# Attention stage: the order of GpSimd's work, two value buffers, and where the second norm's factor is applied

## The diff under test

Three things in the attention phase, and one in the update phase that makes the second possible.

- GpSimd's add of tick k waits until VectorE has finished the scan of tick k (`bn_done`), and since the next scale stands behind the add, so does it. The first two scales are done by VectorE.
- The weighted triangle is gone: VectorE multiplies the scores by the fixed `decay`. The factor `rho` is multiplied into the rows in the update phase by GpSimd, in four quarters, written to a DRAM tensor `normed_rows` and read back by the attention phase in place of the raw rows. So that `rho` is there early, the norms' statistics, roots and reciprocals are done in four quarters within the update's loop.
- The value rows `at_vr` have two buffers, so the copy out of PSUM waits for the add of one tick earlier than before.

```diff
...
@@ -1409,6 +1413,8 @@
         rawx, rawy, rawe = sb("rawx", [P, 2, 2, D]), sb("rawy", [P, 2, 2, D]), sb("rawe", [D, 2, P])
         mid = sb("mid", [P, 2, 4])
         st, w, eps = sb("st", [T, B, 6]), sb("w", [T, 7, B]), sb("eps", [T, B])
+        rho, le = sb("rho", [T, B]), sb("le", [T, 2, B // 4, D])
+        le_out = (s.le_out0, s.le_out1)
         dxt, ones = sb("dxt", [P, 2 * P]), sb("ones", [P, 32])
         rt, us, sg, sm, cf = sb("rt", [B, T]), sb("us", [B, T]), sb("sg", [B, T]), sb("sm", [B, T]), sb("cf", [B, 2, T])
         pt = ctx.enter_context(nc.psum_tensor("up_t", [P, 2, CH], F32))
@@ -1480,7 +1486,7 @@
                     sums(i - 1)
                 products(i)
             sums(n - 1)
-            pe.wait_ge(s.scale_ready, 1)
+            pe.wait_ge(s.scale_ready, 4)
             pe.wait_ge(s.sp_ready, n // 2)
             nc.tensor.transpose(pr[:, 0, 0:T], w[:, 5, :], W["eye"][0:T, 0:T]).then_inc(s.scale_turned, 1)
 
@@ -1501,6 +1507,12 @@
                 at_least(act, s.fy_done, i - 1)
                 nc.scalar.copy(et[:, i % 2, :], pt[:, i % 2, 0:CT]).then_inc(s.vt_ready, 1)
 
+            def root(k):
+
+                part = quarters[k // 2]
+                act.wait_ge(s.aggr, k + 1)
+                nc.scalar.activation(w[:, 4, part], w[:, 3 - k % 2, part], ACT.Sqrt).then_inc(s.act_step, 1)
+
             turned_out(0)
             for i in range(n):
                 if i + 1 < n:
@@ -1508,10 +1520,13 @@
                 act.wait_ge(s.fy_done, i + 1)
                 for q in range(2):
                     nc.scalar.activation(tokens_of(i, 0, q), image_pairs(pu[:, 0, q, 0:CT]), ACT.Relu).then_inc(s.u_in0, 1)
-            act.wait_ge(s.aggr, 1)
-            nc.scalar.activation(w[:, 4], w[:, 3], ACT.Sqrt).then_inc(s.act_step, 1)
-            act.wait_ge(s.aggr, 2)
-            nc.scalar.activation(w[:, 4], w[:, 2], ACT.Sqrt).then_inc(s.act_step, 1)
+                if i >= 4 and i % 2 == 0:
+                    root(i // 2 - 2)
+            for k in range(6, 8):
+                root(k)
+            act.wait_ge(s.le_ready, 4)
+            act.dma_start(le_dram[:, quarters[3]], le[:, 1]).then_inc(s.le_out1, 16)
+            act.wait_ge(s.le_out1, 32)
 
         @block.vector
         def _(dve):
@@ -1533,6 +1548,29 @@
             def sums_out(j):
                 dve.wait_ge(s.fx_done, 2 * j + 2)
                 ve.tensor_copy(row[:, j, :], pr[:, j % 2, 0:CT]).then_inc(s.sp_ready, 1)
+
+            def variances(g):
+                wg = w[:, :, quarters[g]]
+                dve.wait_ge(s.bn_done, B // 4 * (g + 1))
+                norm_statistics(nc, c, st[:, quarters[g]], wg, eps[:, quarters[g]])
+                dve.sem_inc(s.aggr, 1)
+                c.then(ve.tensor_scalar(wg[:, 0], wg[:, 3], EPS, None, ALU.subtract))
+
+            def scales(g):
+                wg = w[:, :, quarters[g]]
+                dve.wait_ge(s.act_step, 2 * g + 1)
+                ve.reciprocal(wg[:, 5], wg[:, 4]).then_inc(s.scale_ready, 1)
+                dve.wait_ge(s.scale_ready, g + 1)
+                c.then(ve.tensor_tensor(wg[:, 1], wg[:, 5], wg[:, 5], ALU.mult))
+                c.then(ve.tensor_tensor(wg[:, 1], wg[:, 1], wg[:, 0], ALU.mult))
+                c.then(ve.tensor_scalar(wg[:, 2], wg[:, 1], EPS, None, ALU.add))
+                dve.sem_inc(s.aggr, 1)
+
+            def ratios(g):
+                wg = w[:, :, quarters[g]]
+                dve.wait_ge(s.act_step, 2 * g + 2)
+                c.then(ve.reciprocal(wg[:, 6], wg[:, 4]))
+                ve.tensor_tensor(rho[:, quarters[g]], wg[:, 5], wg[:, 6], ALU.mult).then_inc(s.rho_ready, 1)
 
             c.then(ve.memset(ones[:, :], 1.0))
             c.then(ve.memset(eps[:, :], EPS))
@@ -1554,24 +1592,17 @@
                     sums_out(i // 2 - 1)
                 if i + 1 < n:
                     stats(i + 1)
-
-            dve.wait_ge(s.bn_done, B)
-            norm_statistics(nc, c, st, w, eps[:, :])
-            dve.sem_inc(s.aggr, 1)
-            c.then(ve.tensor_scalar(w[:, 0], w[:, 3], EPS, None, ALU.subtract))
+                if i % 4 == 3:
+                    variances(i // 4)
+                if i >= 5 and i % 4 == 1:
+                    scales(i // 4 - 1)
+                if i >= 7 and i % 4 == 3:
+                    ratios(i // 4 - 1)
             sums_out(n // 2 - 1)
-            dve.wait_ge(s.act_step, 1)
-            ve.reciprocal(w[:, 5], w[:, 4]).then_inc(s.scale_ready, 1)
-            dve.wait_ge(s.scale_ready, 1)
-            c.then(ve.tensor_tensor(w[:, 1], w[:, 5], w[:, 5], ALU.mult))
-            c.then(ve.tensor_tensor(w[:, 1], w[:, 1], w[:, 0], ALU.mult))
-            c.then(ve.tensor_scalar(w[:, 2], w[:, 1], EPS, None, ALU.add))
-            dve.sem_inc(s.aggr, 1)
+            scales(3)
+            ratios(3)
             dve.wait_ge(s.scale_turned, 1)
             c.then(ve.tensor_copy(rt[:, :], pr[:, 0, 0:T]))
-            dve.wait_ge(s.act_step, 2)
-            c.then(ve.reciprocal(w[:, 6], w[:, 4]))
-            c.then(ve.tensor_tensor(W["rho"][:, :], w[:, 5], w[:, 6], ALU.mult))
 
             dve.wait_ge(s.sums_in, 16)
             c.then(ve.tensor_tensor(us[:, :], us[:, :], rt[:, :], ALU.mult))
@@ -1596,6 +1627,9 @@
                 eng.dma_start(h[0:S, part], h_img.rearrange("n g (t d) -> t (n g) d", d=D)[:, part]).then_inc(rows_in[g], 16)
                 eng.dma_start(h[S:T, part], txt.rearrange("b t d -> t b d")[:, part]).then_inc(rows_in[g], 16)
             loaded = expert_weights(nc, eng, X, d, s.w_in)
+            for g in range(3):
+                eng.wait_ge(s.le_ready, g + 1)
+                eng.dma_start(le_dram[:, quarters[g]], le[:, g % 2]).then_inc(le_out[g % 2], 16)
             eng.wait_ge(s.sp_ready, n // 2)
             rows = usum.rearrange("(j c r h) t -> c h j r t", c=2, r=4, h=2)
             for k in range(2):
@@ -1608,7 +1642,17 @@
             eng.dma_start(coef.rearrange("q b t -> b q t"), cf[:, :, :]).then_inc(s.y_out1, 16)
             eng.wait_ge(s.w_in, loaded)
             eng.wait_ge(s.const_in, 48)
+            eng.wait_ge(s.le_out0, 32)
             eng.wait_ge(s.y_out1, 16)
+
+        @block.gpsimd
+        def _(pool):
+            for g, part in enumerate(quarters):
+                pool.wait_ge(rows_in[g], 32)
+                pool.wait_ge(s.rho_ready, g + 1)
+                if g >= 2:
+                    pool.wait_ge(le_out[g % 2], 16)
+                nc.gpsimd.tensor_tensor(le[:, g % 2], h[:, part], spread_over(rho[:, part], D), ALU.mult).then_inc(s.le_ready, 1)
 
 
 HEAD = 6
@@ -1649,14 +1693,13 @@
         sc = sb("sc", [T, CT])
         lat = sb("lat", [P, 2, HT])
         y = sb("y", [P, 2, CT])
-        vr = sb("vr", [T, NB, D])
+        vr = sb("vr", [T, 2, NB, D])
         e2 = sb("e2", [T, NB, D])
         e2t = sb("e2t", [P, 2, HT])
         le = sb("le", [T, 2, NB, D])
         st = sb("st", [T, 3 * NB, 6])
         w = sb("w", [T, 2, 6, 3 * NB])
         eps = sb("eps", [T, 3 * NB])
-        dk = sb("dk", [T, 2, NB, T])
         ps_s = [ctx.enter_context(nc.psum_tensor(f"at_ps{b}", [P, CH], F32)) for b in range(2)]
         ps_a = ctx.enter_context(nc.psum_tensor("at_pa", [T, CH], F32))
         ps_l = ctx.enter_context(nc.psum_tensor("at_pl", [P, CH], F32))
@@ -1685,7 +1728,7 @@
                         eng.dma_start(cf[:, par, q, :], coef[q].rearrange("(n o b) t -> n o (b t)", o=1, b=NB)[k]
                                       .broadcast_to([P, CT])).then_inc(cf_in[par], 16)
                     at_least(eng, s.fx_done, k - 1)
-                    eng.dma_start(le[:, par], rows_of(k)).then_inc(le_in[par], 16)
+                    eng.dma_start(le[:, par], le_dram[:, bass.ds(NB * k, NB), :]).then_inc(le_in[par], 16)
                 j = k - 3
                 if valid(j):
                     at_least(eng, s.uo_ready, j - 1)
@@ -1707,26 +1750,17 @@
                     xq = W["x"][:, q, bass.ds(CT * j, CT)]
                     gp.tensor_tensor(xq, xq, cf[:, par, 0, :], ALU.mult).then_inc(s.a_ready, 1)
 
-            def weighted(j, par):
-
-                decay = W["decay"][:, :].rearrange("s (o t) -> s o t", o=1).broadcast_to([T, NB, T])
-                at_least(pool, s.s_ready, 2 * (j - 1))
-                gp.tensor_tensor(dk[:, par], decay, spread_over(W["rho"][:, bass.ds(NB * j, NB)], T), ALU.mult).then_inc(s.dk_ready, 1)
-
             def body(k, par, r):
                 if valid(k + 2):
                     scale(k + 2, par, r + 1)
-                    weighted(k + 2, par)
                 j = k - 1
                 if valid(j):
                     pool.wait_ge(h_in[1 - par], 16 * (r + par))
                     pool.wait_ge(s.hq_done, j + 1)
-                    gp.tensor_tensor(hb[:, 1 - par], hb[:, 1 - par], vr[:, :, :], ALU.add).then_inc(s.hq_ready, 1)
-
-            weighted(0, 0)
-            weighted(1, 1)
-            scale(0, 0, 0)
-            scale(1, 1, 0)
+                    if valid(k + 2):
```

(51 more changed lines are left out.)

## The program it belongs to

```python
def step(carry, v_prev):                      # one token of 96, D = 64, n = 256
    x_state, rho = carry
    x_update = relu(v_prev @ Dx.T)
    x_t = 0.97 * x_state + x_update
    x_t = x_t / maximum(sum(abs(x_t), -1), 1e-12)
    a_star = einsum('bdn,bn->bd', rho, x_t)
    y_core = _ln(a_star) @ Dy.T
    y_t = relu(y_core) * relu(x_t)
    v_star = _ln(y_t @ E.T)
    rho_t = 0.97 * rho + _ln(v_prev)[:, :, None] * x_t[:, None, :]
    return (x_t, rho_t), v_star
...
h = concatenate([operator(x), txt], axis=1)   # (128, 96, 64)
h = h + attention(_layernorm(h))              # v_prev is a normed row
h = h + experts(_layernorm(h))                # shared net and 2 of 8 experts
```

## Where the time went without the edit

| | |
|---|---|
| median of 3 runs | 2795.03 us (2794.6 to 2800.79) |
| the profiled execution, its own time | 2794.68 us |
| its span in the profile | 2792.3 us |
| mean granted TensorE clock | 0.926 |
| 2000 to 2240 us: VectorE busy | 220.77 us of 240 |
| same stretch: TensorE busy | 188.52 us |
| same stretch: GpSimd busy | 96.65 us |
| same stretch: ScalarE busy | 105.42 us |
| same stretch: granted clock | 0.88 |

### Its profile

How to read it: one execution, slowest core, us unless ns; L and a number is a source line. 1 busy time by engine, 2 the same in 40 slices (tenths; PEclk the granted TensorE clock), 3 DMA queues, 4 the chain that set the end, 5 groups by cost and what they waited for, 6 DMA issues and landing times. The chain is left out here.

```text
span 2792.3 us, 191356 instructions
## 1 busy us (share of the span) xinstructions
PE 2345.5 (84%) x88271; PEld 1460.2 (52%) x88271; DVE 1976.3 (71%) x3247; ACT 1050.1 (38%) x1793; POOL 536.3 (19%) x635
## 2 busy tenths in 40 slices
PE   5799999887999997799999975867477825899998
PEld 3466666644666664466666641223466622444444
DVE  5688888765888885588888860015699964677776
ACT  3433333252333333433333340002044432677776
POOL 1034422101443220034432100000444300000000
PEclk9799999998999998899999986989689958999999
DMA  3266666517999993389999846992222103688886
GB/s 85 68 152 177 168 156 161 148 52 241 325 320 321 313 308 120 120 276 323 324 313 307 269 143 207 427 294 40 84 84 80 54 21 65 124 144 141 142 143 103
DMA packets 242960, 512.67 MB, mean 184 GB/s; under 512 B 65359, under 2 KB 114831, under 8 KB 222159
## 3 DMA queue, kind: packets, MB, share of 16 engines
q1 hardware_dynamic: 233400, 501.71, 62.6%
q10 hardware_dynamic: 9383, 8.55, 1.4%
HBM read 292.25 MB, written 211.63 MB: 180 GB/s over the span
## 5 line engine op out<-in xcount | busy, mean ns | idle before, releaser
L919 ACT ACTIVATE p_v<-p_ps,k_scale_bias 128x1024 f32<-128x1024 f32 x384 | 441.9, 1200 | 882.8 <-PE p_ps L790 882.8
L900 POOL COPY k_xm<-p_sp 64x288 f32<-64x288 f32 x372 | 259.9, 699 | 1175.8 <-DVE p_sp L323 1159.6
L313 DVE STREAM_TRANSPOSE p_vt<-p_v 128x1024 f32<-128x1024 f32 x384 | 451.3, 1214 | 6.1 <-ACT p_v L919 6.1
L790 PEld LDWEIGHTS p_ps<-k_idfty,p_t 32*64 32x64 f32 x24576 | 292.8, 135 | 179.4 <-issue 179.4
L2162 DVE TENSOR_TENSOR x_ht<-x_ht,x_mask 128x384 f32<-128x384 f32 x512 | 262.9, 555 | 144.3 <-ACT x_ht L2133 113.2
L2133 ACT ACTIVATE x_ht<-x_ph,w_b 128x384 f32<-128x384 f32 x576 | 303.4, 578 | 138.0 <-PE x_ph L2185 138.0
L318 DVE STREAM_TRANSPOSE p_at<-p_ps 128x1024 f32<-128x1024 f32 x192 | 228.5, 1229 | 147.7 <-PE p_ps L291 147.7
L790 PE MATMUL p_ps<-k_idfty,p_t 32*64 32x64 f32 x24576 | 320.5, 237 | 11.5 <-issue 11.5
L799 PEld LDWEIGHTS p_ps<-p_vt 128*32 128x32 f32 x24576 | 221.3, 110 | 97.5 <-issue 97.5
L2185 PE MATMUL x_ph<-x_et,w_w 64*64 64x384 f32 x2304 | 245.6, 490 | 10.9 <-DMA x_et<-expert_inputs 6.5
L2201 PE MATMUL x_pe<-x_ht,w_w 64*64 64x384 f32 x2304 | 244.3, 485 | 11.2 <-DVE x_ht L2162 8.5
(11 more groups left out here) (329 smaller groups left out, 2736.4 us busy)
## 6 DMA issues: line engine op xcount, KB each, us to landing
field<-p_v SPq DMA_DIRECT2D x768, 256.0 KB, 5.6
p_v<-field SPq DMA_DIRECT2D x128, 1024.0 KB
x_mask<-expert_weights SPq DMA_DIRECT2D x32, 1536.0 KB, 14.3
l_v<-field SPq DMA_DIRECT2D x16, 2048.0 KB, 26.8
k_xm<-field SPq DMA_DIRECT2D x12, 2048.0 KB, 28.7
at_cf<-state_coefficients SPq DMA_DIRECT2D x32, 384.0 KB
k_mixw<-field SPq DMA_DIRECT2D x4, 2048.0 KB, 27.2
k_mixw<-in_L_tok_fw_dram SPq DMA_DIRECT2D x48, 144.0 KB, 4.2
```

Source lines behind the costliest of these rows:

```text
L313: return nc.vector.transpose(cols(vt), cols(px.rearrange("p (g m) -> p g m", g=G)))
L790: ins = nc.tensor.matmul(ps[64 * a1:64 * a1 + 64, g, col:col + S], lines, K["idfty"][rows, :], start=False, stop=True, skip_group_check=True)
L900: nc.gpsimd.tensor_copy(view[64 * k:64 * k + 64, :, j, :, G * i:G * i + G], sp[64 * j:64 * j + 64, :, :, 16 * k:16 * k + M1].rearrange("p ...
L919: nc.scalar.activation(field[:, 2 * q:2 * q + 2, CH * half:CH * half + CH], ps[:, e, 2 * q:2 * q + 2, :], ACT.Relu, bias=bias, scale=scale ...
```

## A guess before measuring

VectorE set the attention tick before, TensorE was to set it after. Ticks 37.5 us less, attention start 3 less, update phase 1 to 2 more: 39 us less in sum, 2756 us, range 2743 to 2773.

## Measured

Change in run time: -1.5%.

| | before | after |
|---|---|---|
| median | 2796.63 us (4 runs, 2794.6 to 2800.79) | 2755.07 us (4 runs, 2751.82 to 2757.48) |
| ratio, 95% interval | | 0.9847 (0.9815 to 0.9878) |
| span of the profiled execution | 2792.3 us | 2753.4 us |

A forecast was written before the change was run, and what follows sets the result against it.

The forecast's parts named there:

- the scan is what stretches: Attention phase: VectorE's scan averages 3712 ns against a shortest 1727; the pair should fall from about 7.4 to 3.5 us.
- GpSimd's burst (its add and two scales), moved behind it, costs nothing: Attention phase: GpSimd's burst, started after the scan, falls beside statistics and score products, none of which was long beside GpSimd.
- The tick after: 13.5 us, set by TensorE, 37.5 us less in all: Attention phase: TensorE takes over at 13.5 us a tick, 2.5 less, 15 times, 37.5 us.
- the 4.45 us for the scores on TensorE's path: Attention tick: TensorE's scores counted at 4.45 us, between the first DyT product and a further 4.3 us.
- that work, put at 12.1 us: Attention tick: VectorE's own work was put at 12.1 us, fitting under TensorE's 13.5.
- What the weighing's removal is worth: Attention phase: GpSimd's weighing, 2812 ns each, goes away; counted within the scan pair's fall from about 7.4 to 3.5 us.
- The start of the attention phase, 3 us less: Attention start: two scales on VectorE and a clean scan replace GpSimd's head, estimated 3 us less.
- The update phase, 1 to 2 us more: Update phase: norms in quarters mostly in VectorE's idle time, rows' store ending near the coefficients' own: 1 to 2 us more.

## Afterwards

### Why the prediction came out right, and where its terms were off

The main cause: VectorE's scan no longer runs beside GpSimd's add and scale. The fifteen ticks of the attention phase fell from 241.3 to 188.3 us. With GpSimd's wait for the scan alone taken out again, and all the rest of the change kept, they took 230.3 us and the kernel 2791.68 us, 0.9981 of the kernel before where the whole change gave 0.9847.

- **That the scan is what stretches, and that GpSimd's burst (its add and two scales), moved behind it, costs nothing.** Right. The pair of scans fell from about 7.4 us to 3.4, and VectorE's statistics and score products kept their lengths beside the burst (204 to 209 ns, 541 ns): they have at most one operand in SBUF. The Trainium skill, "SBUF — State Buffer", section "Who interferes with whom", says that a VectorE instruction with two SBUF inputs and a GpSimd instruction that reads SBUF exclude each other, and that whichever issues first goes first. By that rule, the trace agrees: with the add 0.04 us ahead the scan took 6.36 us in place of 1.73, with the scan ahead the add took 2.73 in place of 1.26 (where the recorded starts lie only some hundredths of a us apart, they don't tell which goes first). In one thing the trace goes further, and the trace decides: the scan waited not for one instruction but for all three of the burst.
- **The tick after: 13.5 us, set by TensorE, 37.5 us less in all.** Wrong in size and in the engine; this was the largest error. The tick is 12.55 us, 53.0 us less in all, and VectorE sets it. The first mis-sized term is the 4.45 us for the scores on TensorE's path. That length was read from a stretch whose granted clock was 0.63, right after TensorE had idled for the very scan that the change shortens. With the idle time gone the clock is 1.00 and the scores take 2.96 us; 13.5 less those 1.5 us falls below VectorE's own work. The second is that work, put at 12.1 us: it was the mean tick of 16.0 less the shorter scans, and the mean holds the short ticks in which the pipeline fills. Once it is full, the tick was 17.0 us, and 17.0 less the 4.6 us that the scans lost there is 12.4, near the 12.55 measured. In the same way 13.5, the length of a full tick, was taken from a mean.
- **What the weighing's removal is worth.** The prediction counted it as part of the stretched scan. In the kernel before it wasn't: the scan pair of 8.03 us met the add and the scale alone, and the weighing, listed with 2.9 us, was itself held by the second scan and takes 1.48 alone. It is still worth much. With the order kept and the weighing left on GpSimd (its triangle in one buffer in place of two), the ticks took 216.0 us. It then meets the norm's sums (744 and 643 ns in place of 197), 1.0 us a tick, and TensorE's clock was 0.70 over four early ticks (68.8 us), for a reason that stays open.
- **The second value buffer.** Not priced in the sum. Taken back alone, the ticks took 208.3 us, 20.0 more than with it. Two ticks of 20 us, in which TensorE's clock was 0.62 and 0.63, hold about 14.6 of these.
- **The start of the attention phase, 3 us less.** Right: 18.8 to 16.0 us.
- **The update phase, 1 to 2 us more.** Too small: 5.8 us. The norms in quarters did fit into VectorE's idle time, for the last sums were copied out no later after the start of the phase than before. What cost was the order in SyncE's queue: the sums, on the serial chain, were stored behind a quarter of the rows for which SyncE had to wait (3.7 us), and took 9.5 us to come back in place of 6.1. With the rows stored after the sums, the update phase took 104.0 us, 0.6 more than before.
- **The rest of the program.** It was left out of the sum, and is 11.1 us longer: 3.1 in the operator, 8.0 after the last score product. The operator's code is untouched, and its length was 1859.7 to 1867.2 us over six profiles without following the edits. After the last score product the two kernels without the new DRAM tensor took 565.0 and 566.2 us, the four with it 568.8 to 573.0. Whether that tensor costs something there, or this is the same scatter, stays open.

So 2756 us was met at 2755.07 by terms that cancelled: 15.5 us too little from the ticks, 4 too little loss in the update phase, 11 us that were in no term. That the number came within 1 us is luck; that the scan's order decides, and that the ticks gain more than the rest loses, is not.

### What to carry to other kernels

When some instances of an instruction take several times the shortest, find which engine's instructions they meet, and order the two with a semaphore: here one wait, which holds GpSimd back, gave 42 us of the ticks, because the burst had room elsewhere. When a wait goes, don't price the work behind it by its old length: what TensorE did after an idle stretch was read at a lower clock. Compare a tick of the full pipeline with another such tick, not with a mean that holds the filling ones: 17.0 and 16.1 us here. And work moved off the hot loop into an earlier phase should not stand in a queue ahead of a transfer on that phase's serial chain.

### What the runs showed of the hardware that was not expected

- A scan that comes after the first instruction of a GpSimd burst can wait for more than the instruction in hand: add and two scales back to back, 4.8 us, and then its own 1.73, together 6.36 us. A start 0.04 us after the add's cost 4.6 us there. It isn't always so, and what decides is not shown. In the head of the kernel before, scans and scales took turns, each waiting for the one in hand:

```profile
1975.09 2.91 DVE L1797 TENSOR_TENSOR_SCAN at_x<-at_cf,w_x 128x768 f32<-128x768 f32 x1 [7.38 <-POOL w_x L1708]
1976.35 3.25 POOL L1708 TENSOR_TENSOR w_x<-w_x,at_cf 128x768 f32<-128x768 f32 x1
```
- Even a product of 96x32 elements took 3.03 us in place of 0.19 beside a GpSimd instruction of 3.61 us, and one of 128x96 took 2.48 in place of 0.26. Both had two SBUF operands and came second; that they are small did not help.
- TensorE's granted clock was 0.51 over 17 us in which the engine was busy for all of them, after 10.2 us at 0.98 with 8.91 us busy. No long idle stretch stands before it: the longest wait that the timeline shows there is 1.29 us. (This is the changed kernel with one value buffer.)
